# mLSTM in a two-layer decoder: the running minima of heads 1 to 3 spread by a bf16 product of three parts

### What does this kernel compute?

```python
ig, fg = gates of [q, k, v]                       # one number per token and head
cums = concatenate([0, cumsum(log_sigmoid(fg))])
log_D = cums[i + 1] - cums[j + 1] + ig[j]          # for j <= i
max_log_D = max(log_D, axis=-1)
D = exp(log_D - max_log_D)
C = (q @ k.T) / sqrt(64) * D
normalizer = maximum(abs(C.sum(-1)), exp(-max_log_D))
h = (C / (normalizer + eps)) @ v                   # then a norm of each head
```

### Which lines change?

For heads 1 to 3 the row of NMR is no longer multiplied in float32. VectorE splits NMR into three bf16 parts that add up to it: its rounding, the rounding of the rest, and what is left after that. They lie at partitions 0, 32 and 64 of a bf16 tile of 68 rows, whose other rows are set to zero once. The 0/1 matrix is enlarged to 68 rows, and a bf16 copy of it made at the start, so that one bf16 product adds the three parts of a head. Both spreads of heads 1 to 3 use it; head 0 keeps the two float32 products. VectorE makes the parts in each call right after AT, before it weighs the scores of head 0.

```diff
+PART_ROWS = 2 * COPY_ROW + NH
...
-        self.sel = sb("sel", [COPY_ROW + NH, NH, P])
+        self.sel = sb("sel", [PART_ROWS, NH, P])
+        self.sel_bf = sb("sel_bf", [PART_ROWS, NH, P], BF16)
+        self.max_parts = sb("max_parts", [PART_ROWS, S], BF16)
...
-        size = 29440
+        size = 28928
...
+            dve.memset(core.max_parts[:, :], 0.0)
...
+                    dve.tensor_copy(core.sel_bf[:, :, :], core.sel[:, :, :])
...
+    PARTS, REST, low = core.max_parts, AF, slice(2 * COPY_ROW, PART_ROWS)
+    parts = core.sem(name + "_max_parts_ready")
...
-                pe.matmul(ps[U[h % 2]][:, :], core.sel[0:NH, h, :], NMR[0:NH, :], start=True, stop=True)
-                pe.matmul(ps[M][:, :], core.sel[gc, h, :], NMR[gc, :], start=True, stop=False)
+                if h == 0:
+                    pe.matmul(ps[U[0]][:, :], core.sel[0:NH, 0, :], NMR[0:NH, :], start=True, stop=True)
+                    pe.matmul(ps[M][:, :], core.sel[gc, 0, :], NMR[gc, :], start=True, stop=False)
+                else:
+                    if h == 1:
+                        pe.wait_ge(parts, 1)
+                    pe.matmul(ps[U[h % 2]][:, :], core.sel_bf[:, h, :], PARTS[:, :], start=True, stop=True)
+                    pe.matmul(ps[M][:, :], core.sel_bf[:, h, :], PARTS[:, :], start=True, stop=False)
                 pe.matmul(ps[M][:, :], core.ident_bf[:, :], free(core.maskT_bf[:, :], (0, TT), (1, P)),
                           start=False, stop=True).then_inc(nm, 1)
...
             dve.tensor_scalar(AT, ps[6][:, 0:16], -1.0, None, ALU.mult).then_inc(at, 1)
+            own(dve, dve.tensor_copy(PARTS[g, :], NMR[g, :]))
+            own(dve, dve.tensor_tensor(REST[g, :], NMR[g, :], PARTS[g, :], ALU.subtract))
+            own(dve, dve.tensor_copy(PARTS[gc, :], REST[gc, :]))
+            dve.tensor_tensor(PARTS[low, :], REST[gc, :], PARTS[gc, :], ALU.subtract).then_inc(parts, 1)
...
-    c["sel"] = np.zeros((COPY_ROW + NH, NH, P), np.float32)
-    c["sel"][0:NH] = c["sel"][COPY_ROW:] = sel
+    c["sel"] = np.zeros((PART_ROWS, NH, P), np.float32)
+    for o in (0, COPY_ROW, 2 * COPY_ROW):
+        c["sel"][o:o + NH] = sel
```

### Where does the old version spend its time?

The page is one execution under the profiler, slowest core; times in us unless marked ns, Lnnn a source line. Parts: engine busy times, 40 slices in busy tenths (PEclk is TensorE's granted clock), DMA queues, the critical chain, the costliest instruction groups (busy, mean ns, idle before and its releaser), DMA issues. The chain is left out here.

```text
span 3165.1 us, 46321 instructions
## 1 busy us (share of the span) xinstructions
PE 2708.5 (86%) x15756; PEld 1681.9 (53%) x15756; DVE 1705.3 (54%) x3591; ACT 1498.1 (47%) x3363; POOL 965.2 (30%) x928
## 2 busy tenths in 40 slices
PE   5989888987989888888989888879999888859993
PEld 2557444454557444444566444545565444439993
DVE  4653456754654456655644456646644466535555
ACT  4625256643634355625533465426442565426661
POOL 1026311212026311212045222220154222137772
PEclk9989999998989999999989999999989999979997
DMA  2003000001013000000012000010021000047773
GB/s 83 2 21 118 30 1 1 1 1 35 2 44 123 1 1 1 1 21 15 21 45 102 0 1 1 1 35 1 21 77 70 1 1 1 1 105 227 220 220 124
DMA packets 87315, 140.36 MB, mean 44 GB/s; under 512 B 30538, under 2 KB 49684, under 8 KB 86048
## 3 DMA queue, kind: packets, MB, share of 16 engines
q1 hardware_dynamic: 81392, 125.34, 12.8%
q0 software_dynamic: 5696, 12.11, 1.3%
HBM read 124.95 MB, written 12.61 MB: 43 GB/s over the span
## 5 line engine op out<-in xcount | busy, mean ns | idle before, releaser
L1873 POOL TENSOR_TENSOR work<-work,KF 128x512 f32<-128x512 f32 x160 | 203.2, 1270 | 692.2 <-PE ps L1930 691.3
L1188 PE MATMUL ps<-parts 128*128 128x512 f32 x1440 | 353.6, 407 | 26.4 <-DVE work L1363 16.4
L253 PE MATMUL ps<-ident_bf 128*128 128x512 bf16 x1092 | 283.1, 402 | 93.0 <-DVE work L2194 27.0
L1188 PEld LDWEIGHTS ps<-parts 128*128 128x128 f32 x1440 | 282.1, 198 | 100.8 <-issue 38.0
L1195 POOL TENSOR_TENSOR parts<-work,parts 128x256 fp32r<-128x256 f32 (+1 forms) x252 | 284.7, 1145 | 64.3 <-ACT parts L1643 42.0
L2181 DVE TENSOR_TENSOR work<-ps,TB 128x512 f32<-128x512 f32 x320 | 205.9, 685 | 121.1 <-PE ps L1943 120.2
L2108 ACT ACTIVATE work<-work 128x512 f32<-128x512 f32 x320 | 195.4, 631 | 128.4 <-DVE work L2181 128.2
L253 PEld LDWEIGHTS ps<-ident_bf 128*128 128x128 bf16 x1092 | 101.1, 102 | 259.4 <-DVE work L2194 34.9
L1943 PE MATMUL ps<-work,W1S 64*128 64x512 f32 x640 | 180.6, 640 | 15.9 <-DVE work L2181 15.7
L1951 PE MATMUL ps<-work,W2B 128*64 128x512 f32 x640 | 172.6, 616 | 17.7 <-ACT work L2093 17.6
L1195 DVE TENSOR_TENSOR parts<-work,parts 128x512 fp32r<-128x512 f32 x172 | 143.1, 832 | 55.6 <-ACT parts L1307 55.0
(11 more groups left out here) (306 smaller groups left out, 5405.7 us busy)
## 6 DMA issues: line engine op xcount, KB each, us to landing
work<-in_w_e_dram SPq DMA_DIRECT2D x184, 256.0 KB, 3.2
work<-in_w_e_dram SPq DMA_DIRECT2D x40, 768.0 KB, 4.4
work<-in_w_qkv_dram SPq DMA_DIRECT2D x4, 3072.0 KB
work<-gates_dram SPq DMA_DIRECT2D x32, 256.0 KB, 3.5
tokens_dram<-X SPq DMA_DIRECT2D x8, 512.0 KB, 3.8
work<-results_dram SPq DMA_DIRECT2D x8, 512.0 KB, 5.5
work<-in_x_dram SPq DMA_DIRECT2D x5, 512.0 KB, 6.8
R<-in_ctx_dram SPq DMA_DIRECT2D x4, 512.0 KB, 4.0
```

Source lines behind the costliest of these rows:

```text
L253: pe.matmul(core.ps[bank][:, :], core.ident_bf[:, :], free(core.ident_bf[:, :], (0, TT), (1, P)), start=True, stop=True)
L1188: last = pe.matmul(out, self.W[a][slot][:, at(k):at(k) + P], rhs(b, k), start=start and n == 1, stop=stop and n == 3 * len(ks))
L1873: pool.tensor_tensor(SC[:, 8 * g:8 * g + 8], SC[:, 8 * g:8 * g + 8], core.KF[:, v // 4:v // 4 + 8], ALU.add).then_inc(kf, 1)
```

### How long did it take before?

| | |
|---|---|
| time, median of 3 | 3161.45 us |
| the profiled execution's own time | 3167.01 us |
| its span in the trace | 3165.1 us |
| TensorE (PE) busy | 2708.5 us, 86% |
| VectorE (DVE) busy | 1705.3 us, 54% |
| ScalarE (ACT) busy | 1498.1 us, 47% |
| GpSimd (POOL) busy | 965.2 us, 30% |
| granted TensorE clock, mean | 0.947 of full |
| L863, spread for the tiles below the diagonal | 64 halves, 37.6 us |
| L864, spread for the diagonal tiles | 64 halves, 37.8 us |
| L865, the mask added | 32, 12.9 us |

### What was predicted before the run?

TensorE's float32 spreads were taken to set the pace where the change acts. 22 heads x 0.63 plus 2 x 1.15 make 16.2 us; less 1.7, 14.5 us saved: 3147 us, between 3138 and 3155.

### Did it help?

The edit saved 0.56% of the run time.

The changed kernel takes 3142.24 us (median of 8 runs, 3133.39 to 3149.47) where the kernel before takes 3159.64 us beside it (8 runs, 3153.65 to 3167.7): ratio 0.9944, 95% interval 0.9927 to 0.996, or 17.4 us less.

What follows compares the result with a forecast made beforehand.

Steps and rivals of the forecast that it cites:

- The path: Where the change acts, TensorE sets the pace: ScalarE's exponential waits for the mask's product; heads 2 and 3 share TensorE's unbroken row.
- the saving of a head: Spreads of heads 1 to 3: two bf16 products take 0.43 us in place of 1.06, saving 0.63 us at full clock.
- Four operations bounded by 0.68 us each: VectorE before weighing head 0: four new operations take 2.72 us plus short waits, just fitting 2.74 us of idle time.
- up to 2 us of loss: If VectorE's parts don't fit its idle time, each call loses 0.1 to 0.3 us, at most 2 in all.
- the 1.7 us that was taken off the sum: Deduction from 16.2 us for VectorE's parts not fitting, the longer set-up and weight loads that don't hide.
- The set-up: Start of the program: it gains a memset and a cast, well under 1 us.
- way to the other side: Further calls caught at half clock lose about 9 us each; three would give about 3174 us; slower by over 0.2%: 0.06.
- The half-clock credit for the first call: First call, clock near half, spread-to-mask distance 2.01 us: two heads should save about 1.15 us each.

### Why was the prediction right, and what it mis-sized?

**The cause.** The forecast was 3147 us, 14.5 us less, between 3138 and 3155; measured were 3142.24, 17.4 less. The main cause is TensorE's time in the spreads, on the path of every call: an mLSTM call that loses no time to the clock (a call at full clock, below) shrinks from 36.33 to 34.14 us, 2.19 us less, and 8 calls make 17.5 us. With the parts made by VectorE but the float32 products left in place, a call took 36.34 us, so neither VectorE's work nor the moved buffers shorten or lengthen it. That kernel and the changed one differ by these products alone: their traces, at mean clocks of 0.951 and 0.950, differ by 18.2 us, of which 8 x 2.20 = 17.6 are the calls. With each bf16 spread issued twice, a call took 35.45 us, 1.31 longer for 1.29 us of added products. In the calls the account closes from both sides.

**The path** was right. That ScalarE waits for the mask's product after head 1's spread, and that the spreads of heads 2 and 3 stand in TensorE's unbroken row, held: each of the three steps between the heads' mask products fell by 0.72 to 0.74 us.

**The term that was mis-sized in the calls** is the saving of a head, put at 0.63 us from start-to-start distances (1.06 for the float32 pair, 0.43 for two bf16 products); it is 0.72. The 0.63 itself is right (0.44 us from the first spread to the mask's product after the change). What was missing is the way into the pair: a float32 spread starts about 0.1 us later after the product ahead of it than a bf16 one. Head 1's spreads started 2.81 us after the score products ahead of them, and 2.71 after the change. With only one of the two spreads in bf16 the float32 one started 0.31 us after it, where a bf16 one starts after 0.22.

**The float32 pair.** It had to be read as a pair. With one of the two spreads in bf16, the other in float32 on its own still held TensorE for 1.06 us, as long as both together, and the call grew to 36.96 us, 0.63 us over the kernel before. Replacing half of the pair loses time; the whole gain comes with the second half. The Trainium skill, "TensorE: Matmul & The Clock Gate", Part 3 on packing small matmuls, says that products placed on different 32-row groups of the array run concurrently; the trace agrees, with 1.06 us for two on rows 0 and 32 and 1.06 us for one. The Trainium skill, "FP8 and Floating Point Precision", TensorE Precision Notes, gives true float32 four passes; by that, an estimate with the 0.214 us of a bf16 product for a pass is 0.86 us, and the trace has 1.06, nearly five bf16 products.

**VectorE.** Four operations bounded by 0.68 us each, 2.72 in all against 2.74 us of idle time, with up to 2 us of loss allowed for, were too dear: the casts took 0.41 and 0.42 us, the four together 2.29, and 0.52 us of the wait was left over. (The loss was given as up to 0.3 us a call, which makes 2.4 in 8 calls, not 2.) Part of the 1.7 us that was taken off the sum was for this, and nothing of it was due in the calls.

**The set-up** was put at well under 1 us more and became 2.3 us longer: 2.0 us pass in the wait for its loads, among them a 0/1 matrix of 136 KB in place of 72, and 0.3 in the new cast. So the 1.7 us taken off came out near by luck, since the loss came in another place than was thought of.

**The clock.** The forecast's way to the other side, a stretch at half clock that costs further calls about 9 us each, did not come after the change: the first call and the third were longer, by 1.5 and 1.3 us, and before it two calls, by 10.2 us in all. The half-clock credit for the first call (two heads at 1.15 us) was no fixed part of the kernel: that call took 44.93 us in one trace of the kernel before, and 36.33 in traces of the same kernel with a pause of 1.1 or 2.2 us in the set-up. At full clock all heads save 0.72 us, and the count is 24 x 0.72 = 17.3.

**What stays open.** The whole time does not always follow the calls. The first two columns are measured against the kernel before beside it: the median, and eight times what a call at full clock differs. The last two are of each kernel's one trace: its span less eight calls at full clock, and the mean granted clock.

| | median, us | 8 calls, us | rest of the span, us | clock |
|---|---|---|---|---|
| the kernel before | | | 2874.5 | 0.947 |
| the change | -17.4 | -17.5 | 2868.1 | 0.950 |
| the change, a pause ahead | -14.7 | -17.4 | 2871.4 | 0.950 |
| the parts made but unused | +5.0 | 0 | 2868.7 | 0.951 |
| one spread of two in bf16 | +16.4 | +5.0 | 2875.8 | 0.948 |
| the bf16 spreads issued twice | +9.6 | -7.0 | 2881.2 | 0.946 |
| the kernel before, 8 memsets ahead | -1.3 | 0 | 2873.7 | 0.948 |
| the kernel before, 16 memsets ahead | +5.0 | 0 | 2874.5 | 0.951 |

The medians of the three kernels that take the change apart are off by 5, 11 and 17 us from their calls, beyond their intervals. About 2 us of each is the longer set-up. Part of the rest goes with the clock: the two that are furthest off, with one spread in bf16 and with the spreads issued twice, have lower clocks and larger remainders than the change. At two levels, full and half, a mean of 0.946 over 3164.8 us is 342 us at half clock, and 0.951 over 3159.4 us is 310. For the spreads issued twice, 11 us lie in stages that weren't edited, and in a stretch where 444.7 us became 450.7 TensorE was at half clock for 44.4 us in place of 34.1. Such a size needs no edit: 25 executions of the kernel before took from 3153.21 us, at a mean clock of 0.952, to 3177.43, at 0.944. But the order is not strict (16 memsets ahead), and why the clock fell more in some kernels is not settled: a pause ahead of all the work did not move the whole clearly, so the place in time after the start is not shown to be the reason.

That the change's own remainder is 0.1 us is therefore partly luck. Its interval reaches from 12.6 to 23.1 us; the set-up took back 2.3 us; and the clock may have given some, with a mean of 0.951 in its 8 runs against 0.949 in 39 executions of the kernel before beside the other runs, an estimated 309 and 323 us at half clock.

### What carries over to other kernels?

Cost a product by the distance to the start of the next one, including the way into it, and look whether its neighbour runs beside it: half of a pair that runs side by side can't be sold alone. New work for an idle engine is free where the idle time ahead of its next wait holds it, which the row of that wait shows. Count what a change adds to the set-up from the rows of the set-up too. Where the clock moves by itself, compare calls at full clock, stage by stage, beside the whole time, since the whole can move by several microseconds that no edit put there.

### What was not expected of the hardware?

- One float32 product of 4 rows and 512 columns costs TensorE 1.06 us, and two of them on rows 0 and 32 together cost the same 1.06 us; a bf16 product of 68 rows costs 0.22.
- Going from a bf16 product of 68 rows to a float32 one of 4 took 0.31 us from start to start, to another bf16 one 0.22.
- A cast of 36 x 512 float32 to bf16 took VectorE 0.41 us, a subtraction of the same size 0.68; on 4 partitions in place of 36 they took 0.42 and 0.68.
- Issuing a few more products in the mLSTM (10 us in all) was followed by 11 us more in stages without any edit, with TensorE busy longer and its mean clock at 0.946 against 0.950. The kernel before alone ranged over 24 us in 25 executions, at mean clocks from 0.944 to 0.952.
